# Making GpSimd's scatters of the second batch wait for TensorE's latest mark ahead of their place

**Profile.** One profiled execution on the slowest core, in us unless ns is written; L12 is line 12 of the kernel. 1 busy time (PEld: TensorE's weight loads), 2 busy tenths in 40 slices (PEclk: granted clock), 3 DMA queues, 4 the chain that ended last, 5 costly groups with the idle time before them and its releaser, 6 DMA issues.

```text
span 1605.5 us, 26501 instructions
## 1 busy us (share of the span) xinstructions
PE 1321.7 (82%) x9451; PEld 836.2 (52%) x9451; DVE 1041.5 (65%) x2748; ACT 872.0 (54%) x1245; POOL 681.9 (42%) x862
## 2 busy tenths in 40 slices
PE   6477847776889997799999999999998576888876
PEld 5243533333668785344445544444444435877765
DVE  6766787867543547787885777788782543444666
ACT  3588538785532342367875766676676212444540
POOL 7566155755110105222336524422375444555551
PEclk9699978998999998578999999898899687999998
DMA  2690000013211100000000000000044534555765
GB/s 91 236 347 1 1 0 1 1 66 106 75 37 46 37 20 28 1 1 1 2 1 2 1 1 2 2 1 1 22 155 162 201 115 140 168 176 180 244 211 216
DMA packets 69143, 124.40 MB, mean 77 GB/s; under 512 B 7318, under 2 KB 55190, under 8 KB 67992
## 3 DMA queue, kind: packets, MB, share of 16 engines
q1 hardware_dynamic: 56728, 85.99, 16.4%
q0 software_dynamic: 12288, 36.72, 6.2%
HBM read 60.29 MB, written 62.39 MB: 76 GB/s over the span
## 4 chain that ended last, share of the span: by engine, by line
PE 52%; DVE 24%; ACT 10%; issue 5%; POOL 4%; another core or an unknown queue 3%; DMA 2%; SPq 0%; POOLq 0%; DVEq 0%; ACTq 0%
PE psum L2473 9%; PE psum L2359 8%; PE psum L2448 7%; PE psum L2679 6%; DVE psum L3071 5%; PE psum L2578 4%; DVE probs L3091 4%; PE psum L2420 3%; PE psum L2702 3%; ACT probs L2804 3%; PE psum L2599 2%; PE psum L363 2%; PE psum L2462 2%; PE psum L2380 2%
## 5 line engine op out<-in xcount | busy, mean ns | idle before, releaser
L2802 ACT ACTIVATE probs<-psum,exp_shift 128x1024 f32<-128x1024 f32 (+1 forms) x320 | 324.9, 1030 | 136.1 <-PE psum L2448 132.8
L3071 DVE CUSTOM_DVE_ANT_0 psum<-psum,stage 128x512 f32<-128x512 f32 (+3 forms) x512 | 288.8, 616 | 65.9 <-PE psum L2420 65.4
L3728 POOL TENSOR_SCALAR_AFFINE_SELECT probs<-probs 128x512 f32<-128x512 f32 x192 | 140.8, 745 | 366.3 <-ACT probs L2802 264.0
L2448 PE MATMUL psum<-qt,kt 32*128 32x512 f32 (+5 forms) x1152 | 239.1, 449 | 48.0 <-ACT probs L2804 21.2
L3091 DVE TENSOR_TENSOR probs<-probs 128x1024 f32<-128x1024 f32 (+1 forms) x136 | 170.4, 1297 | 61.1 <-ACT probs L2804 60.8
L2448 PEld LDWEIGHTS psum<-qt,kt 32*128 32x128 f32 (+1 forms) x1152 | 105.7, 196 | 189.0 <-issue 78.9
L2420 PE MATMUL psum<-kt,qt 32*128 32x512 f32 (+3 forms) x768 | 187.6, 438 | 18.6 <-DVE neg_max L3071 12.5
L2473 PE MATMUL psum<-probs,v 128*32 128x256 f32 (+3 forms) x2048 | 174.9, 439 | 1.9 <-POOL probs L3728 1.9
L3799 POOL DMA_INDIRECT results<-sp_y,sp_row x128 | 125.4, 979 | 107.8 <-ACT sp_y L2863 48.1
L2804 ACT ACTIVATE probs<-psum 128x1024 f32<-128x1024 f32 (+1 forms) x160 | 140.4, 946 | 6.7 <-PE psum L2448 6.6
L3074 DVE TENSOR_REDUCE neg_max<-psum 128x1 f32<-128x256 f32 (+3 forms) x256 | 111.8, 483 | 45.3 <-PE psum L2420 44.6
(11 more groups left out here) (362 smaller groups left out, 2606.0 us busy)
## 6 DMA issues: line engine op xcount, KB each, us to landing
many_x<-blank SPq DMA_DIRECT2D x2, 10240.0 KB, 50.6
sp_xs<-many_x SPq DMA_DIRECT2D x64, 320.0 KB
sp_w<-in_sparse SPq DMA_DIRECT2D x8, 1280.0 KB, 7.9
x_turned<-results SPq DMA_DIRECT2D x8, 768.0 KB
sp_back<-results SPq DMA_DIRECT2D x8, 768.0 KB, 10.6
sorted_x<-blank SPq DMA_DIRECT2D x2, 1152.0 KB, 6.5
sorted_y<-y SPq DMA_DIRECT2D x18, 128.0 KB, 1.7
rows<-in_x SPq DMA_DIRECT2D x4, 512.0 KB, 7.1
```

Of the source, the lines that this page charges most:

```text
L2448: inst = pe.matmul(psum[:, base - early:base + QCH - q0], A.kt[rows, k_slot, key * P:(key + 1) * P], A.qt[rows, q_slot, c * QCH + q0 - ear ...
L2802: inst = act.activation(dst, view, ACT.Exp, bias=exp_shift[:, 0:1])
L3071: inst = dve.tensor_tensor_reduce(src, src, causal_bf[:, (4 - cols) * P:4 * P], -1.0, -MASKED, ALU.add, ALU.min, dst)
L3728: pool.affine_select(out=dst, in_=dst, compare_op=ALU.is_ge, fill=0.0, base=0, pattern=[[0, 4], [1, P]], channel_multiplier=-1).then_inc(p ...
```

**Old kernel.**

| what | us |
|---|---|
| time, median of 3 runs | 1603.87 |
| the three runs | 1602.92, 1603.87, 1616.11 |
| the profiled execution | 1607.29 |
| its span, first to last instruction | 1605.5 |
| TensorE busy | 1321.7 |
| VectorE busy | 1041.5 |
| ScalarE busy | 872.0 |
| GpSimd busy | 681.9 |

**Task.**

```python
scores = jax.nn.sigmoid(x @ gate_w)                      # 32 experts
topk_w, topk_i = jax.lax.top_k(scores, TOP_K)            # 6 of them for each token
topk_w = topk_w / (jnp.sum(topk_w, axis=-1, keepdims=True) + 1e-20)
combine = jnp.sum(jax.nn.one_hot(topk_i, N_EXP, dtype=topk_w.dtype) * topk_w[..., None], axis=1)
g = jnp.einsum('td,edf->tef', x, wg); u = jnp.einsum('td,edf->tef', x, wu)
routed = jnp.einsum('tef,efd,te->td', jax.nn.silu(g) * u, wd, combine)
shared = jax.nn.silu(hidden_states @ sg) * (hidden_states @ su) @ sd
return routed + shared
```

**Change tried.** One expression. A scatter of parts 1 and 2 had an empty `after`; now it has TensorE's newest mark ahead of its place, as a scatter of part 0 already had. The order of the work on every engine stays as it was.

```diff
-                            scatter_singly=[lambda i=i: scatter(i, 1, () if part else (latest["PE"],))
+                            scatter_singly=[lambda i=i: scatter(i, 1, (latest["PE"],))
                                             for i in range(t0 * TOP_K, (t0 + n) * TOP_K)])
```

**Forecast.** GpSimd's unbroken scatters delay TensorE's marks. Of 11 us won, 5.2 - 0.6 = 4.6 us remain: 1607.29 becomes 1602.7, and 1599 because the median of runs lies 3.4 us below the profiled execution; range 1584 to 1613.

**Outcome.** Faster: a run takes 0.82% less time than it did.

The kernel after takes 1592.78 us (median of 8 runs, 1589.94 to 1598.72) against 1604.03 us before (8 runs, 1598.45 to 1616.11): ratio 0.9918, 95% interval 0.9891 to 0.9946 (the two medians alone give 0.9930). In a later set of runs the same pair gave 0.9951 (0.9908 to 0.9994). So the change wins between 0.1 and 1.1%. The forecast was 1599, in a range of 1584 to 1613 and most likely between 1592 and 1604, with "same" as the likeliest outcome: sign and range hold, but the time lies at the very edge of the likeliest stretch, since the gain was put at 4.6 us and is more than twice that.

What follows compares the result with a forecast made beforehand.

Steps and rivals of the forecast that it cites:

- same: Whole kernel: time within one per cent (16 us) of before, neither 1588 or less nor 1620 or more; chance 0.74.
- the holds: Second batch's scatters: while GpSimd issues without pause, TensorE's marks reach other engines many microseconds late; pieces of 12.13 and 19.92 us.
- a run's first 14 us are free: Second run of 24 scatters: nothing held at first, the hold catching TensorE some 14 us into the run.
- First run: First 24 scatters: logits read near 1279, silu 13 us earlier, second route's rows known near 1297.6, 11 us earlier.
- The forecast stop at s6: Seventh scatter of the first 24: GpSimd stops for held logits, a pause of 2.4 us, seen at 1279.
- GpSimd's end: End of the 48 scatters: 60.8 us of scatters from 1269 plus pauses, 1340 against 1339.44 before.
- The second run and the loss: Last 24 scatters: run unbroken, hold returns as pairs begin; only 4.6 us of the 11 won are left.
- two pairs slip through: Start of the pairs: two pairs pass before the hold, at 2.6 us each, winning 5.2 us.
- the last release: End of the second run: hold lasts 3.7 us past the last scatter, to 1343.7, costing 0.6 us.
- Full release: Rival, second run: pauses keep marks free to the end, pairs start at 1317, 18 us won, 1586 us; chance 0.20.
- Lock-step: Rival: marks stay late and hold GpSimd, last ten scatters wait for down(3,1), 16.3 us lost, 1620 us; chance 0.15.
- No effect: Rival: long pieces have another cause, such as slow matmuls or instruction loads; scatters end at 1355.8, 1604 us; chance 0.20.

Runs made afterwards that it cites:

- one_per_four: Kernel before, no added waits, GpSimd filling an unread buffer once (0.98 us) after every fourth of the 48 scatters; ratio 0.9889 to before.
- spread: Kernel after, with later scatters laid out further: two per shared-expert step, the rest singly among the first six pairs, each waiting for TensorE's mark; 0.9986 to before.
- memset_pauses: Kernel before, no added waits, GpSimd clearing spare words three times after every fourth scatter of the second batch; ratio 1.0033 to before.
- Spread_early: Kernel after, scatters two per step then singly among pairs, the first four of the second batch waiting only for their route; 0.9873, again 0.9867 to before.
- first_half_waits: Against kernel before, only the first 24 scatters of the second batch wait for TensorE's latest mark; ratio 0.9958 to before.

**Why the prediction was right, and where it was off.**

**The theory.** That GpSimd's unbroken scatters keep TensorE's marks from the other engines, and that stopping them frees the marks, was the prediction's root. It stands: without scatters the holds are gone, with short breaks they are gone, with the first run unbroken they are there (9.40 us). Two parts of it were too narrow. I took the break to work because GpSimd waits for the held mark itself; a fill does as well. And I read that a run's first 14 us are free; in runs of six scatters, 7.6 us long, marks are already held by 2 us. Whether a hold there reaches over a break of 1 us isn't told apart.

**First run.** Counted in before's time (0.97 us added), s0 came at 1269.9 (forecast 1269), the logits' reader at 1277.0 (1279). The forecast stop at s6 for the logits isn't there: their mark wasn't held long enough to stop GpSimd. The stop came at s8, 4.49 us, where I had 3.8. The first silu came at 1281.3, not at 1285.4: I had made it wait for gate and up products, and it reads the gate product alone. The second index was known at 1293.7 instead of 1297.6. This part was to win 11 us and won 14.9.

**GpSimd's end.** Forecast 1340, seen at 1336.9 in before's time. The pauses inside the 48 were put at 2.4, 3.8, 2 and up to 4 us, with 60.8 us of scatters; the trace has 4.49 and 2.52 only (the second behind 1300, from where I had GpSimd wait no more), and 1268.96 + 60.8 + (4.49 - 0.30) + (2.52 - 0.30) = 1336.2, in after's own time, against 1335.93 seen.

**The second run and the loss.** This was the step that decided the number. That the hold catches the kernel again when the pairs begin, and that two pairs slip through, came as forecast: pairs 0 and 1, the third held. A pair takes 2.82 us (1343.89 to 1346.71), 5.6 for two, near my 5.2. Mis-sized was the other term, the last release. I had it 0.6 us later than in before; pair 2's turn at 1337.71 is 80.5 us behind the common zero, the first turn of before 85.0: 4.5 us earlier. So 5.6 + 4.5 = 10.1 us, which is the 11.07 us of pair 2's gates less the 0.97. The term was off by 5.1 us: 3.1 from GpSimd's earlier end, 1.9 from a release 1.8 us behind the last scatter, not 3.7; I had 1.8 to 3.7 and took the upper end here.

One thing in this step was wrong in kind: I let the hold last unbroken to the end of the scatters, and then end for all marks. But one mark came through in their midst, with GpSimd issuing at its usual 1.27 us: pair 0's gates end on TensorE at 1315.52 and are read at 1328.58. Pair 2's turn, right behind them, ends at 1315.96 and is read only at 1337.71. What lets one mark through inside a run stays open. It is luck that the first part's error of 3.9 us doesn't show in the time: pair 2 waited for a mark that came only behind the last scatter, however early the pairs began.

**The rivals.** *Full release* did not happen, since the last 25 scatters are one run. But it can be had: one_per_four keeps the marks free through pair 7, and the limit that the prediction gave this rival, pair 8's load behind the last scatter, is what binds then. *Lock-step* did not happen: down(3,1) was read at 1311.39, far ahead of the 1327 from which it would have decided. *No effect* fell with the first ScalarE row. By the rule of the Trainium skill, TensorE: Matmul & The Clock Gate (The cost: per-tile semaphore tail), tens of nanoseconds stand behind each mark; beside GpSimd's long runs the trace doesn't agree: the same reader waits 12.16 us in before and shows no wait for that mark with one scatter.

The other page, the Trainium skill, DMA: Bandwidth & Descriptors (Rules for kernel authors), would have each scatter issued as early as it can be. The runs agree with it where the last scatter is concerned: in spread and memset_pauses pair 8 waits 10.78 and 30.41 us for what was issued late. Spread_early, which lets four go sooner and ends 2.2 to 3.3 us ahead of spread, goes with it too. Elsewhere they don't: first_half_waits starts its first scatter 5.0 us later behind the common zero than before does (11.48 against 6.44 us) and ends 9.0 us ahead of it.

**What to carry to other kernels.**

Where a stretch of the chain is given to no engine and GpSimd issues indirect transfers through it, look at how many it issues in a row: here runs of four with breaks of 1 us left no wait on an unnamed releaser over 2.3 us, in runs of six to twelve TensorE's marks were held by 2 to 7 us, in unbroken ones by up to 16 (the last shared down product of before ends at 1327.14 and is read at 1343.13). Break such runs by a short piece of other work on GpSimd, as the fills did, or by a wait, and count what the breaks add to the last transfer: it has a reader too, and a kernel that frees the marks can lose the same time there, as memset_pauses did. A wait acts only where it isn't yet met; of the 48 added here, three stopped anything.

**What was not expected of the hardware.**

It is TensorE's marks that are held, on their way to ScalarE, VectorE and GpSimd; marks of the other engines pass where the trace shows any. In after, while pair 0's gates (1315.52) wait unseen, ScalarE's copy ends at 1317.25 and TensorE goes on with it at 1317.39. While pair 2's turn (1315.96) waits unseen, ScalarE's silu ends at 1328.91 and VectorE reads it at 1328.94, VectorE's product ends at 1329.30 and TensorE reads it at 1329.36. A busy GpSimd is harmless: in memset_pauses it works through 33 us of fills among the scatters, and up to pair 8 no wait on an unnamed releaser is left. Whether it is the number of transfers that wait in GpSimd's software queue or the issuing itself that holds the marks wasn't told apart: every break here gives both a rest.
